# Tail of a vision tower on one core: causal attention by halves of the queries, early values as one full block

## The edit

The 64 queries of an image are cut into an early half (0 to 31) and a late half. Early queries see the first 32 keys alone, late ones all 64. So the score rows are now all four experts by 32 queries: one product gives 4 heads x 32 keys (128 columns), one gives 4 heads x 64 keys (256 columns), 384 columns in place of 512. The exponential, the copy and the transposes (three in place of four) follow; the maximum and the subtraction are done once for each half. The early half's keys of all four heads fill one transposed block, so its values are a block diagonal over four heads (`vbd0`), which VectorE writes by four copies from the value product. The layout of everything behind the loop becomes [half of the queries, head, dim] on the partitions. GpSimd multiplies by the padding mask for images 0 to 23. The gate products run group by group. Two tables are loaded at the start of the tail. The filler products behind the gate go from 24 to 14, and the table load for the logarithm stands before the squares.

```diff
@@ tiles and tables
+TAIL_LATE = [("back", 1024), ("rep", 512)]
+S2 = H // 2
+SCORES = NH * S2 + NH * H
+        vbd0 = [sb("vbd0", [128, B // 2, 64]), spare_h[:, 4096:5120].rearrange("p (b n) -> p b n", b=B // 2)]
+        def early_values(j):
+            return vbd0[j // 16][:, j % 16, :]
@@ GpSimd
-            nc.gpsimd.memset(resid[:], 0.0).then_inc(t_zero2, 1)
+            pool.wait_ge(s_acc, 4 * NL * PAIRS)
+            nc.gpsimd.memset(vbd0[1], 0.0).then_inc(t_zero2, 1)
+            for m in range(12):
+                q4 = qv[:, 2 * m:2 * m + 2]
+                pool.wait_ge(s_oc, m + 1)
+                nc.gpsimd.tensor_tensor(q4, q4, alive[:, 2 * m:2 * m + 2, :].unsqueeze(2).to_broadcast([128, 2, NE, S2]),
+                                        ALU.mult).then_inc(s_q, 1)
@@ TensorE, scores(i)
-                for eh in range(2):
-                    t = mm(bank(i % 2)[:, 256 * eh:256 * eh + 256],
-                           lq[:, i, 2 * eh:2 * eh + 2, :].rearrange("p a b -> p (a b)"),
-                           kr[:, i].rearrange("p a b -> p (a b)"), start=True, stop=True)
-                t.then_inc(s_sc, 1)
+                mm(bank(i % 2)[:, 0:128], lq[:, i, 0].rearrange("p e s -> p (e s)"), kr[:, i, :, 0:S2], start=True, stop=True)
+                mm(bank(i % 2)[:, 128:384], lq[:, i, 1].rearrange("p e s -> p (e s)"),
+                   kr[:, i].rearrange("p a b -> p (a b)"), start=True, stop=True).then_inc(s_sc, 1)
@@ TensorE, turn_prob(j)
-                for k in range(4):
+                for k in range(3):
@@ TensorE, attend(j)
+                to = bank(4 + q % 2)[:, 128 * (j % 4):128 * (j % 4) + 128]
+                early, later = probT[:, j % 2, 0:128], [probT[:, j % 2, 128 * k:128 * k + 128] for k in (1, 2)]
                 for k in range(4):
-                    mm(bank(4 + q % 2)[32 * k:32 * k + 32, 128 * (j % 4):128 * (j % 4) + 128], vbd[:, j, k % 2, :],
-                       probT[:, j % 2, 128 * k:128 * k + 128], start=True, stop=True)
+                    mm(to[32 * k:32 * k + 32, :], early_values(j)[:, 32 * k:32 * k + 32] if k < 2 else vbd[:, j, k - 2, :],
+                       early if k < 2 else later[k - 2], start=True, stop=True)
@@ TensorE, gate
-            def gate(e2):
-                for g in range(4):
-                    pe.wait_ge(s_q, 4 * g + 4)
-                    t = mm(gates[32 * g:32 * g + 32, :], cst["gate"][:, 32 * e2:32 * e2 + 32],
-                           qv[:, 8 * g:8 * g + 8, e2, :], start=(e2 == 0), stop=(e2 == 1), skip_group_check=True)
+            def gate(g):
+                pe.wait_ge(s_q if g < 3 else s_ql, 4 * g + 4 if g < 3 else 4)
+                for e in range(NE):
+                    t = mm(gates[32 * g:32 * g + 32, 0:256], cst["gate"][:, 32 * e:32 * e + 32],
+                           qv[:, 8 * g:8 * g + 8, e, :], start=(e == 0), stop=(e == NE - 1), skip_group_check=True)
@@ TensorE, behind the gate
-            stay_busy(2, 24)
+            stay_busy(2, 14)
...
-            fold_experts(0, 0)
-            fold_resid(1)
+            pe.wait_ge(s_ml, 2)
+            pe.wait_ge(s_res, 1)
             repeat_gate(7)
-            fold_experts(0, 1)
-            for e2 in range(2):
-                fold_experts(1, e2)
-                variance(0) if e2 == 0 else None
+            fold_resid()
+            for eh in range(2):
+                fold_experts(eh)
+            variance(0)
             variance(1)
@@ TensorE, fold_experts: after four multiplies each, in quarters of 64 x 64
+                pe.wait_ge(s_ml, 4 * eh + 4)
+                for e in (2 * eh, 2 * eh + 1):
+                    for k in range(2):
+                        for sh in range(2):
+                            g, to = slice(64 * sh, 64 * sh + 64), 64 * (sh ^ k)
+                            t = mm(centred[k][to:to + 64, :], cst["foldc"][g, :], qv[g, 16 * k:16 * k + 16, e, :],
+                                   start=False, stop=(e == NE - 1), skip_group_check=True)
@@ TensorE, last products
-                for m in range(4):
-                    for hf in range(2):
-                        at = 68 * m
-                        t = mm(final[k][hf][:, at:at + 68], fo[64 * hf:64 * hf + 64, k, 128 * m:128 * m + 128],
-                               cst["last"][64 * hf:64 * hf + 64, :], start=True, stop=True)
+                for hf in range(2):
+                    for m in range(4):
+                        for b2 in range(2):
+                            for sh in range(2):
+                                g = slice(64 * (sh ^ k), 64 * (sh ^ k) + 64)
+                                to, of = 64 * b2 + S2 * sh, S2 * (8 * hf + 2 * m + b2)
+                                t = mm(final[k][hf][to:to + S2, 68 * m:68 * m + 68], fo[g, k, of:of + S2],
+                                       cst["last"][g, :], start=True, stop=True)
@@ ScalarE
+            copy(little[:, 5, 0:1], cst["eps"], ACT.Ln)
             square(0)
-            copy(little[:, 5, 0:1], cst["eps"], ACT.Ln)
             square(1)
...
+            copy(little[:, 5, 1:2], cst["eps"], ACT.Ln)
             square(2)
-            copy(little[:, 5, 1:2], cst["eps"], ACT.Ln)
             square(3)
@@ VectorE, front step "V": early values
+                    for n in range(NH):
+                        vec.tensor_copy(vbd0[q // 2][S2 * n:S2 * n + S2, at:at + 8, D * n:D * n + D],
+                                        got[0:S2, :, n // 2, n % 2, :])
@@ VectorE, differ(i): once for each half
+                k, halves = i % 2, ((0, 128, S2), (128, SCORES, H))
+                for h in range(2):
+                    vec.tensor_reduce(small[:, k, 4 * h:4 * h + 4], got[h], AX.X, ALU.max).then_inc(t_dve, 1)
...
+                vec.tensor_tensor(to[0], got[0], wide(small[:, k, 0:4], S2), ALU.subtract)
+                dve.wait_ge(t_dve, chain[0])
+                vec.tensor_tensor(to[1], got[1], wide(small[:, k, 4:8], H), ALU.subtract).then_inc(s_df, 1)
@@ VectorE, divide(m)
-                dve.wait_ge(s_oc, m + 1)
-                q4 = qv[:, 2 * m:2 * m + 2]
-                vec.tensor_tensor(q4, q4, alive[:, 2 * m:2 * m + 2, :].unsqueeze(2).to_broadcast([128, 2, 2, H]),
-                                  ALU.mult).then_inc(s_q, 1)
+                if m >= 12:
+                    dve.wait_ge(s_oc, m + 1)
+                    q4 = qv[:, 2 * m:2 * m + 2]
+                    vec.tensor_tensor(q4, q4, alive[:, 2 * m:2 * m + 2, :].unsqueeze(2).to_broadcast([128, 2, NE, S2]),
+                                      ALU.mult).then_inc(s_ql, 1)
```

More of the change, by code:

```diff
@@ L35 @@
 TAIL = [("ident", 128), ("w_attn", 128), ("hl", 256), ("hl_b", 1), ("wq", 256), ("wk", 64), ("wv", 64),
-        ("kmask", 4), ("vmask", 4), ("pick", 46), ("gate", 64), ("gate_b", 16), ("rep", 256), ("back", 1024), ("foldc", 64),
+        ("kmask", 4), ("vmask", 4), ("pick", 46), ("pick0", 60), ("gate", 128), ("gate_b", 16), ("foldc", 64),
         ("ones16", 128), ("cen", 128), ("fc1", 128), ("fc1_b", 1), ("fc2", 128), ("fc2_b", 1), ("ln_g", 1),
         ("ln_b", 1), ("fnorm_g", 1), ("fnorm_b", 1), ("eps", 1), ("last", 68)]
+TAIL_LATE = [("back", 1024), ("rep", 512)]
+S2 = H // 2
 def dft_constants():
@@ L190, in build @@
             at += n
+        at, late_c = 0, conv[:].rearrange("p l n -> p (l n)")
+        for name, n in TAIL_LATE:
+            cst[name] = late_c[:, at:at + n]
+            at += n
         ident = cst["ident"]
@@ L263, in build @@
         s_table = sem("t_table")
+        s_table2 = sem("t_table_late")
         s_sc = sem("t_sc")
@@ L271, in build @@
         s_q = sem("t_q")
+        s_ql = sem("t_q_last")
         s_num = sem("t_num")
@@ L460, in _ @@
                     load_halo((l + 1) * PAIRS)
+            sp.wait_ge(s_acc, 4 * NL * PAIRS)
+            n = sum(n for _, n in TAIL)
+            for at, m in ((0, 1024), (1024, 512)):
+                sp.dma_start(late_c[:, at:at + m], tail_d[:, n + at:n + at + m]).then_inc(s_table2, 16)
             for k in range(2):
@@ L522, in _ @@
             nc.gpsimd.memset(ebd[:], 0.0).then_inc(t_zero2, 1)
+            nc.gpsimd.memset(vbd0[0][:], 0.0).then_inc(t_zero2, 1)
             for p in range(PAIRS):
@@ L950, in spread_divisors @@
                 pe.wait_ge(s_rec, m // 4 + 1)
+                if m == 0:
+                    pe.wait_ge(s_table2, 32)
                 if 1 <= m <= 12:
@@ L984, in _ @@
                 spread_divisors(m)
-            for e2 in range(2):
-                gate(e2)
+            for g in range(4):
+                gate(g)
             def repeat_gate(n):
-                g, e2 = 2 * (n // 4) + n % 2, n // 2 % 2
+                g, eh = n % 4, n // 4
                 if n == 7:
                     pe.wait_ge(s_ml, 1)
-                mm(replica(n), cst["rep"][32 * g:32 * g + 32, 128 * e2:128 * e2 + 128], gsT[32 * g:32 * g + 32, :],
-                   start=True, stop=True).then_inc(s_rep, 1)
@@ L996, in fold_resid @@
-            def fold_resid(k):
```

(114 more changed lines are left out.)

49 lines of the change are left out of this document (24 added, 25 removed).

## What the kernel has to compute

```python
sx = jnp.einsum('bsh,ndh->bnsd', x, hl_w) + hl_b[None, :, None, :]   # b 32, s 64, 4 heads of d 16
pad = sx == 0
q = jnp.einsum('bnsd,neod->bneso', sx, wq)                           # 4 experts e
k = jnp.einsum('bnsd,nod->bnso', sx, wk)
v = jnp.einsum('bnsd,nod->bnso', sx, wv)
causal = jnp.where(jnp.tril(jnp.ones((s, s), bool)), 0.0, -jnp.inf)
scores = jnp.einsum('bnesd,bntd->bnest', q, k) * d ** 0.5 + causal
att = jax.nn.softmax(scores, axis=-1)
qkv = jnp.einsum('bnest,bntd->bnesd', att, v)
qkv = jnp.where(pad[:, :, None], 0.0, qkv)
out = jnp.transpose(qkv, (0, 1, 3, 2, 4)).reshape(b, nh, s, ne * d)
gs = jax.nn.softmax(jnp.einsum('bnsf,nef->bnse', out, gate_w) + gate_b[None, :, None, :], axis=-1)
mixed = jnp.einsum('bnsed,bnse->bnsd', out.reshape(b, nh, s, ne, d), gs)
resid = sx[jnp.arange(nh), jnp.arange(nh)]
hn = layernorm(mixed + resid, ln_g, ln_b)
# then fc1, relu, fc2, layernorm(hx + fx), and a gate over the heads by softmax(fout @ fgate_w.T)
```

## The kernel as it stood

| | us |
|---|---|
| device time, median of 3 (1118.54 to 1121.93) | 1119.32 |
| device time of the profiled execution | 1112.63 |
| span of the profiled execution | 1110.5 |
| TensorE matmul busy in the span | 1041.2 (94%) |
| VectorE busy | 603.6 (54%) |
| ScalarE busy | 464.8 (42%) |
| GpSimd busy | 152.8 (14%) |
| TensorE, scores (L908), 128 passes of 128x256 | 35.1 |
| ScalarE, exponentials (L1214), 32 of 128x512 | 20.0 |
| ScalarE, copies of the transposed rows (L1209), 32 | 19.0 |
| chain of waits: the last products (L1051), 32 passes | 2.36 |

### One profiled run, no edit

One profiled execution on the slowest core, in us unless ns is written; L12 is line 12 of the kernel. 1 busy time (PEld: TensorE's weight loads), 2 busy tenths in 40 slices (PEclk: granted clock), 3 DMA queues, 4 the chain that ended last, 5 costly groups with the idle time before them and its releaser, 6 DMA issues.

```text
span 1110.5 us, 48745 instructions
## 1 busy us (share of the span) xinstructions
PE 1041.2 (94%) x22512; PEld 550.6 (50%) x22512; DVE 603.6 (54%) x560; ACT 464.8 (42%) x895; POOL 152.8 (14%) x299
## 2 busy tenths in 40 slices
PE   5899999899999999899999998999999999899985
PEld 2555555555455554645545555544433433466743
DVE  5677788655556665555556665301232313487854
ACT  3355655223333333133334342233543434666524
POOL 2022122011011111011111110012112121200000
PEclk9999999999999999999999999999999999999998
DMA  9288888479889888488888887478766453000001
GB/s 322 61 208 208 213 191 239 137 219 270 248 250 261 242 226 240 134 246 262 260 257 268 244 239 196 128 182 201 186 147 154 118 128 84 7 3 1 2 1 19
DMA packets 66715, 194.28 MB, mean 175 GB/s; under 512 B 22256, under 2 KB 24816, under 8 KB 59248
## 3 DMA queue, kind: packets, MB, share of 16 engines
q1 hardware_dynamic: 54224, 138.19, 46.7%
q0 software_dynamic: 12288, 52.97, 17.5%
HBM read 138.13 MB, written 52.95 MB: 172 GB/s over the span
## 4 chain that ended last, share of the span: by engine, by line
PE 85%; DVE 7%; issue 4%; ACT 4%; DMA 0%; DVEq 0%; ACTq 0%
PE psum L662 16%; PE psum L648 15%; PE psum L694 12%; PE psum L676 7%; PE psum L633 5%; PE psum L620 5%; PE psum L566 5%; PE psum L553 4%; PE psum L605 2%; PE psum L908 2%; PE psum L710 2%; PE psum L718 1%; DVE wspec L1377 1%; DVE vt L1315 1%; DVE xt L1286 1%
## 5 line engine op out<-in xcount | busy, mean ns | idle before, releaser
L1096 ACT ACTIVATE x_now<-psum,conv_bias 128x512 f32<-128x512 f32 x256 | 156.7, 687 | 376.0 <-PE psum L676 286.8
L1315 DVE STREAM_TRANSPOSE vt<-psum 128x1024 f32<-128x1024 f32 x64 | 126.0, 1969 | 173.6 <-PE psum L620 173.5
L1286 DVE STREAM_TRANSPOSE xt<-x_now 128x1024 f32<-128x1024 f32 x100 | 199.4, 2032 | 15.2 <-ACT x_now L1096 9.0
L1292 DVE STREAM_TRANSPOSE ft<-psum 128x1024 f32<-128x1024 f32 x50 | 100.9, 2017 | 187.7 <-PE psum L553 187.7
L662 PE MATMUL psum<-halo,conv 64*32 64x512 f32 x3072 | 188.0, 593 | 6.4 <-issue 6.3
L648 PE MATMUL psum<-halo,conv 128*128 128x512 f32 x384 | 182.0, 609 | 0.7 <-ACT x_now L1096 0.7
L497 POOL DMA_DIRECT2D activations<-x_now x192 | 94.4, 492 | 596.8 <-PE psum L662 408.4
L346 ACT ACTIVATE spec<-psum 32x128 f32<-32x128 f32 x372 | 143.5, 386 | 70.6 <-PE psum L566 66.8
L694 PEld LDWEIGHTS psum<-dft,vt 64*64 64x64 f32 x8192 | 130.2, 135 | 75.1 <-issue 73.6
L694 PE MATMUL psum<-dft,vt 64*64 64x64 f32 x8192 | 145.7, 221 | 1.3 <-issue 1.3
L648 PEld LDWEIGHTS psum<-halo,conv 128*128 128x128 f32 x384 | 67.3, 188 | 88.0 <-issue 79.7
(11 more groups left out here) (158 smaller groups left out, 779.3 us busy)
## 6 DMA issues: line engine op xcount, KB each, us to landing
halo<-activations SPq DMA_DIRECT2D x768, 132.0 KB, 3.5
activations<-x_now POOLq DMA_DIRECT2D x192, 264.0 KB, 4.0
wspec<-in_spec SPq DMA_DIRECT2D x64, 256.0 KB, 5.4
xcol<-in_xcol SPq DMA_DIRECT2D x16, 384.0 KB, 5.4
x_now<-in_ser SPq DMA_DIRECT2D x2, 1024.0 KB, 6.6
spec<-in_onehot SPq DMA_DIRECT2D x8, 256.0 KB, 5.2
wspec<-in_causal SPq DMA_DIRECT2D x8, 256.0 KB, 6.0
consts<-in_tail SPq DMA_DIRECT2D x6, 185.0 KB, 5.6
```

Source lines behind the costliest of these rows:

```text
L1096: copy(x_now[:, k, 16 * u:16 * u + 16, 0:G], acc[u].rearrange("p (i j) -> p i j", j=G), ACT.Prelu, bias=conv_bias[:, l:l + 1], alpha=SLOPE ...
L1286: vec.transpose(xt[:, 32 * m:32 * m + 32, :], src).then_inc(s_xt, 1)
L1315: vec.transpose(vt[:, k].rearrange("p h r o -> p (h r) o").rearrange("p y o -> p o y"), backed.rearrange("p a b -> p (a b)").rearrange("p ...
```

## Measured

Faster: a run takes 1.1% less time than it did.

The changed kernel took 1103.78 us (median of 4, 1098.44 to 1105.19) against 1118.93 us of before in the same comparison: a ratio of 0.9887, 95% interval 0.985 to 0.9924, or 12.6 us less. Two later comparisons of the same pair, of 12 executions each, gave smaller gains: 0.9943 (0.991 to 0.9975, 6.4 us) and 0.9915 (0.9883 to 0.9947, 9.5 us). A ratio is not the quotient of the two medians: these differ by 15.2, 4.8 and 5.5 us.

The account below looks back on a forecast made before the run. TensorE was taken to set the pace of the loop over the images. Terms: -9 (loop) + 2 - 1 - 1.5 + 0.7 = about -9 us, from 1119.3 to 1110.5 us, range 1104 to 1117.

Parts of the forecast that it names:

- The loop over the images: Tail loop over 32 images, about 94 us: TensorE sets the pace, and lighter TensorE work gives 9 us.
- 12 us of passes: In the loop: narrower scores save 0.24 us and one transpose fewer 0.15 us per image, 9 of 12 us counted.
- nine tenths of the shorter loop: In the loop: VectorE's busy share would go to about nine tenths, from 18.95 of 25 us before.
- The padding multiplies: In the loop: VectorE sheds the masking multiply to GpSimd, 0.21 us per image.
- The rival in which VectorE takes over: VectorE bounds the loop, slowed by GpSimd; loop gives nothing, gate and last products cost 3 to 4 us; about 1123; slower: 0.04.
- Behind the loop: From the gate to the end: four terms, +2, -1, -1.5 and +0.7 us.
- Gate products group by group, +2: Behind the loop: the four column groups no longer overlap (ten passes took 1.90 us), costing 2 us.
- Half the columns in the gate's softmax and a shorter filler, -1: Behind the loop: gate softmax on half the columns, filler of 5.55 us cut to 14 products, saving 1 us.
- Table load, -1.5: Between the last two squares: the 1.28 us load and its 0.2 us instruction move into an idle stretch, saving 1.5 us.
- Last products "double in number", +0.7: At the kernel's end: the last products double in number, costing 0.7 us.

Follow-up runs that it names:

- the second profile of the changed kernel: The changed kernel run again with nothing edited: 1111.53 us against 1116.31 before, ratio 0.9943.

## Afterwards

### Why the prediction came out right, and where its reasons did not

The forecast was 8.8 us less, to 1110.5 us, with a range of 1104 to 1117. Measured were 12.6, 6.4 and 9.5 us less in three comparisons. The direction held, and the size in the main: the first median, 1103.78 us, lies 0.2 us below the range, while the ratio of that comparison puts the forecast's 1119.3 us at 1106.7, inside it. The terms did not hold. The loop gave nothing in place of 9 us, the part behind it gave 4.0 in place of a loss of 0.2, and these together explain 4 us, not 9: that the total came out near the forecast was luck in part.

The loop over the images was to give 9 us. It gave nothing: 91.0 us before, 90.7 to 92.7 us after. The main cause is TensorE's clock. In all three profiles of the changed kernel it falls to 1.2 GHz for 14 to 17 us at the start of the loop, in two of them for 3.4 us more later, and in none of three profiles of the kernel before (one of them with fillers). With 15 filler products in the pauses ahead of the loop the fall is gone, the loop takes 84.1 us, and the kernel 8.5 us less on the same chip by the medians. The same fillers gave the kernel before 1.7 us, within an interval that holds zero. No step of the forecast looked at the clock. It could not have been read from the profile of before, which shows 1.00 there, though its trace does show the pauses.

At full clock the loop gives 6.9 us, and this is the term whose size was off. The forecast took 12 us of passes from TensorE and counted 9 of them. Put back at full clock, that work added 9.4 us of busy time, not 12, and 5.4 us of time; 4 us became waits. VectorE was to be busy for nine tenths of the shorter loop; it was for three quarters. The padding multiplies put back on it cost 1.0 us in the loop and 0.4 us behind it, so VectorE is not the bound, and GpSimd's multiplies do not slow it (a quotient takes 412 ns beside them, 413 before). The rival in which VectorE takes over is out.

Behind the loop the forecast had +0.2 us in all; measured were -4.0 (60.8 to 56.8 us). The parts:

- Gate products group by group, +2: they cost about 0.5 us, 4.6 from first start to end where before had 4.1. Of these, 2.0 us pass while VectorE still divides and masks. Side by side again they saved 0.5 us.
- Half the columns in the gate's softmax and a shorter filler, -1: it was -2.2, from 6.5 to 4.3 us between the gate's end and the first replica. The filler alone is 1.1 of it: with 24 filler products again, the stretch grew by that much. The other 1.0 is not the softmax either: in the kernel before, the chain runs from the gate over four passes of the residual (`1063.11 1.01 PE psum L999 x4`) and the filler, and these passes now stand behind the replicas, which the forecast did not mention. VectorE's softmax ended 4.8 us behind the gate in the kernel before, hidden by that work, and 4.3 us behind it after, so halving its columns counts for 0.5 us, and only because the filler became shorter.
- Table load, -1.5: with both loads put back the chain grew by 1.4, but 1.1 of it at the first pair of squares, which the forecast had left out, and 0.3 at the second, because the fourth square waits for TensorE's products nearly as long. From the first replica to the third square the kernel before took 22.0 us, the changed one with the load put back 22.6 and without it 21.5: more than half of the 1.1 us only makes good what the new order costs there.
- Last products "double in number", +0.7: they become 128 passes from 32, four times as many, and take 1.99 us in place of 2.36. Narrow products on separate quarters of the array overlap: each of the 128 lasts 218 ns by its median. The count and the sign were wrong; from their start to the end the kernel took 0.8 us less.
- Not in the forecast: 0.9 us less between the last scores and the gate. It goes with narrower products and earlier masks; putting all masks on VectorE gave back 0.4 of it, and the rest no run took apart.

One thing stays open. From the last convolution result on, the profiles show 2.4 to 4.5 us less than before, and the medians of the two later comparisons 4.8 and 5.5 us less, but the first comparison of four executions shows 12.6 by its ratio. Its four executions of the changed kernel had a mean clock of 0.987 to 0.992, the twelve of the second comparison 0.978 to 0.989, so they were less at half clock; that may be why they were faster, but no profile shows where. The time ahead of the tail, 949 to 960 us for the same code, scatters by 11 us; nothing in the runs says that the change shortens it.

Why the clock falls in the changed kernel and not in the one before is shown only in part. The longest pause of TensorE ahead of the fall is 2.65 us and was 2.23, since the first two images' scores are shorter; in the 5 us around it TensorE is busy for 1.69 us, in the same 5 us of before for 1.96. But with the old score columns put back pause and busy time were 2.23 and 1.96 us again, and the clock fell all the same, for 6.8 us. So less work ahead of the loop is not the whole reason.

The Trainium skill, TensorE: Matmul & The Clock Gate, section "What's actually happening", says that the slow clock is the default and activity releases it, and that the window of its monitor is free-running and does not reset when a kernel starts. The trace agrees that sparse activity comes ahead of the fall (pauses of 2.65, 0.81 and 0.68 us). That activity releases the clock is not borne out so simply: in one profile TensorE was busy for 14.40 of 14.40 us and stayed at half. The phase of the window is not shown here, though it would fit that the fall began at no fixed point, 7.1 to 9.5 us after the last convolution result in six profiles.

### What to carry to other kernels

A kernel whose TensorE work is cut can lose the gain to the clock: look at the granted clock wherever a pause stands ahead of a dense stretch, before and after the change, and price a filler in the pause; here 15 small products took 6.7 us off the loop, where the work taken from TensorE was worth 5.4. Compare parts of a kernel only at the same clock: two of these experiments said "no difference" until fillers held it, and then 5.4 and 1.4 us. An instruction on the chain, as the table load here, is worth only its lead over the next thing that the same step waits for.

### What the runs showed of the hardware that was not expected

- TensorE stayed at half clock while it was busy all the time: 14.40 of 14.40 us in the second profile of the changed kernel, from 960.6 to 975.0 us.
- With more passes in the loop the clock came back after 6.8 us, in one profile; with fewer after 13.7 to 20.5 us, in five.
- 128 passes of 68 columns with weights 32 wide took 1.99 us, 32 passes with weights 128 wide took 2.36, as pieces of the two chains.
- GpSimd takes 727 ns for a multiply of 128 x 256 that takes VectorE 425, and VectorE's quotients beside it are no slower (412 ns against 413).
